# Attention values as stacked high and low columns, joined on VectorE a step later

### Which function is being tuned?

```python
q = (x @ wq).reshape(b, n, H, DH).transpose(0, 2, 1, 3)
k = (ctx @ wk).reshape(b, j, H, DH).transpose(0, 2, 1, 3)
v = (ctx @ wv).reshape(b, j, H, DH).transpose(0, 2, 1, 3)
sim = jnp.einsum('bhid,bhjd->bhij', q, k) * SCALE
sim = jnp.where(mask[:, None, None, :], neg, sim)
attn = jax.nn.softmax(sim, axis=-1)
out = jnp.einsum('bhij,bhjd->bhid', attn, v)
out = out.transpose(0, 2, 1, 3).reshape(b, n, INNER)
return out @ wo + bo
```

### Which lines change?

A value tile now holds, for each head, 64 high columns and 64 low columns side by side. `attend` multiplies it by the low and by the high probabilities, and each head has its own 256 columns of PSUM: partitions 0 to 63 hold the sum over the high values, partitions 64 to 127 the cross part over the low values. ScalarE copies the cross part of both heads to SBUF, VectorE adds it to the high part in two additions (`join_pair`, one step later), ScalarE makes the high half of the sum and GpSimd, no longer VectorE, the low half. In TensorE's step the value matmuls move behind the output projection and the extra work. On ScalarE and VectorE the extra bank (values, rows) is split at the end of its own step, no longer at the start of the next one, and ScalarE copies the first head's transposed probabilities ahead of the exponentials. The two memsets of the padded tiles are gone. The diff without the semaphores' declarations and a renamed buffer:

```diff
...
              for n, k in enumerate(KINDS)}
         stage = at("stage", 64 * KB, [P, 4 * WCOLS])
         PT = at("probs_t_hi", 104 * KB, [P, 2, 2, ST, S], F32R), at("probs_t_lo", 112 * KB, [P, 2, 2, ST, S], F32R)
-        VP = at("vpad_hi", 120 * KB, [P, 2, ST, HG, P], F32R), at("vpad_lo", 128 * KB, [P, 2, ST, HG, P], F32R)
+        VS = at("v_stack", 120 * KB, [P, 2, ST, HG, 2, DH], F32R)
+        cross, joined = at("cross", 128 * KB, [DH, 2, S]), at("joined", 130 * KB, [P, 2, S])
         QK = at("qk_hi", 136 * KB, [P, 2, 2, S], F32R), at("qk_lo", 144 * KB, [P, 2, 2, S], F32R)
         OT = at("heads_t_hi", 140 * KB, [P, 4, S], F32R), at("heads_t_lo", 148 * KB, [P, 4, S], F32R)
         SM = at("scores", 152 * KB, [P, 2, ST, S])
...
             def both(ap):
                 return ap.unsqueeze(1).to_broadcast([P, ST, D])
 
+            def lo_of_pair(i):
+                pool.wait_ge(o_hi, i + 1)
+                wait(pool, out_done, i - 3)
+                pool.tensor_tensor(OT[1][:, i % 4, :], joined[:, i % 2, :], OT[0][:, i % 4, :].bitcast(F32),
+                                   ALU.subtract).then_inc(o_lo, 1)
+
             def norm_input(u):
                 pool.wait_ge(xstat_ready, u + 1)
                 norm_rows(0, rows[u % RING], rows[u % RING]).then_inc(qrow_ready, 1)
...
                 if i + 1 < NPAIR:
                     normalise(i + 1, 0)
                     normalise(i + 1, 1)
+                if i >= 2:
+                    lo_of_pair(i - 2)
                 split_late(i)
                 if p == 0:
                     residual(u)
...
                     norm_output(u - 1)
                 if p == 5 and u >= 1:
                     affine_output(u - 1)
+            lo_of_pair(NPAIR - 2)
+            lo_of_pair(NPAIR - 1)
             for i in range(NPAIR, NPAIR + 4):
                 split_late(i)
             bias_rows(0)
...
             def attend(i):
                 g, p = i // 2, i % PAIRS
                 pe.wait_ge(pj_lo, EVENT[("v", g)] + 1)
-                wait(pe, o_lo, i)
+                wait(pe, joined_ready, i)
                 for h in range(2):
                     pe.wait_ge(t_lo, 2 * i + h + 1)
                     for j in range(ST):
-                        last = product(pe, ps_pv[:, 0:S], tuple(v[:, g % 2, j, 2 * (i % 2) + h, :] for v in VP),
-                                       tuple(x[:, i % 2, h, j, :] for x in PT), h == 0 and j == 0, h == 1 and j == ST - 1)
+                        v = VS[:, g % 2, j, 2 * (i % 2) + h, :, :].rearrange("p s d -> p (s d)")
+                        for x in (PT[1], PT[0]):
+                            last = pe.matmul(ps_pv[:, h * S:(h + 1) * S], v, x[:, i % 2, h, j, :], start=h == 0 and j == 0 and x is PT[1],
+                                             stop=j == ST - 1 and x is PT[0], skip_group_check=True)
                 last.then_inc(pv_done, 1)
 
             def output(i):
...
                     transpose_probs(i, 1)
                 if i + 2 < NPAIR:
                     project_qk(i + 2)
-                if 1 <= i <= NPAIR:
-                    attend(i - 1)
                 if i >= 4 and i % 2 == 0:
                     output(i - 4)
                     output(i - 3)
                 extra = extra_event(i)
                 if extra is not None:
                     {"v": project_v, "xq": transpose_rows, "xc": transpose_ctx, "h": transpose_first}[extra[0]](extra[1])
+                if 1 <= i <= NPAIR:
+                    attend(i - 1)
                 if i >= NPAIR - 1:
                     up_dense(0, i - (NPAIR - 1))
             transpose_step(1)
...
                 else:
                     down(step, range(FC))
 
-        def vpad_half(vp, g, odd):
-
-            return vp[:, g % 2, :, odd:HG:2, DH * odd:DH * odd + DH]
-
-        def v_half(bank, odd):
-            return bank[:, :].rearrange("p (t h d) -> p t h d", t=ST, d=DH)[:, :, odd:HG:2, :]
+        def v_part(g, s):
+
+            return VS[:, g % 2, :, :, s, :].rearrange("p t h d -> p (t h) d")
+
+        def v_rows(bank):
+            return bank[:, :].rearrange("p (a d) -> p a d", d=DH)
 
         def flat(ap):
             return ap.rearrange("p a b -> p (a b)")
...
                 bank = ps_pj[m % 2]
                 act.wait_ge(pj_done, m + 1)
                 if kind == "v":
-                    if k == 0:
-                        act.wait_ge(pad_ready, 2)
                     wait(act, pv_done, 2 * (k - 1))
-                    for odd in range(2):
-                        last = act.activation(vpad_half(VP[0], k, odd), v_half(bank, odd), ACT.Copy)
+                    last = act.activation(v_part(k, 0), v_rows(bank), ACT.Copy)
                 elif kind == "qk":
                     wait(act, s_done, 2 * (k - 1))
                     last = act.activation(flat(QK[0][:, k % 2, :, :]), bank[:, :], ACT.Copy)
...
                 wait(act, pv_done, i - 1)
                 act.activation(flat(PT[0][:, i % 2, h, :, :]), ps_t[h][:, :], ACT.Copy).then_inc(t_hi, 1)
 
+            def cross_of_pair(i):
+                act.wait_ge(pv_done, i + 1)
+                act.activation(flat(cross[:, :, :]), ps_pv[DH:P, :], ACT.Copy).then_inc(cross_ready, 1)
+
             def hi_of_pair(i):
-                act.wait_ge(pv_done, i + 1)
+                act.wait_ge(joined_ready, i + 1)
                 wait(act, out_done, i - 3)
-                act.activation(OT[0][:, i % 4, :], ps_pv[:, 0:S], ACT.Copy).then_inc(o_hi, 1)
+                act.activation(OT[0][:, i % 4, :], joined[:, i % 2, :], ACT.Copy).then_inc(o_hi, 1)
 
             early(0)
             early(1)
...
             early(4)
             exps(0, 0)
             exps(0, 1)
+            hi_of_bank(extra_event(-1))
             for i in range(NPAIR):
-                extra = extra_event(i - 1)
-                if extra is not None:
-                    hi_of_bank(extra)
+                extra = extra_event(i)
+                hi_of_probs(i, 0)
                 if i + 1 < NPAIR:
                     exps(i + 1, 0)
-                hi_of_probs(i, 0)
-                if i + 1 < NPAIR:
                     exps(i + 1, 1)
                 if i + 2 < NPAIR:
                     hi_of_bank(("qk", i + 2))
                 hi_of_probs(i, 1)
+                if extra is not None:
+                    hi_of_bank(extra)
+                if i >= 2:
+                    hi_of_pair(i - 2)
                 if i >= 1:
-                    hi_of_pair(i - 1)
+                    cross_of_pair(i - 1)
                 if i == 2 * PAIRS:
                     act.wait_ge(wg_in, 16)
                     act.activation(WG[0][:, :], flat(wg_raw[:, :, :]), ACT.Copy).then_inc(wg_split, 1)
...
                         act.wait_ge(raw_in[k], 16 * (load + 1))
                     act.activation(hi, src, ACT.Copy).then_inc(w_hi, 1)
 
+            hi_of_pair(NPAIR - 2)
             gelu_dense(0)
+            cross_of_pair(NPAIR - 1)
             hi_of_pair(NPAIR - 1)
             for step in range(STEPS):
                 e = HP * step
...
                 bank = ps_pj[m % 2]
                 dve.wait_ge(pj_hi, m + 1)
                 if kind == "v":
-                    for odd in range(2):
-                        last = dve.tensor_tensor(vpad_half(VP[1], k, odd), v_half(bank, odd),
-                                                 vpad_half(VP[0], k, odd).bitcast(F32), ALU.subtract)
+                    last = dve.tensor_tensor(v_part(k, 1), v_rows(bank), v_part(k, 0).bitcast(F32), ALU.subtract)
                 elif kind == "qk":
                     last = dve.tensor_tensor(flat(QK[1][:, k % 2, :, :]), bank[:, :], flat(QK[0][:, k % 2, :, :]).bitcast(F32),
                                              ALU.subtract)
...
                 dve.tensor_tensor(flat(PT[1][:, i % 2, h, :, :]), ps_t[h][:, :], flat(PT[0][:, i % 2, h, :, :]).bitcast(F32),
                                   ALU.subtract).then_inc(t_lo, 1)
 
-            def lo_of_pair(i):
-                dve.wait_ge(o_hi, i + 1)
-                dve.tensor_tensor(OT[1][:, i % 4, :], ps_pv[:, 0:S], OT[0][:, i % 4, :].bitcast(F32),
-                                  ALU.subtract).then_inc(o_lo, 1)
+            def join_pair(i):
+
+                dve.wait_ge(cross_ready, i + 1)
+                wait(dve, o_lo, i - 1)
+                for h in range(2):
+                    last = dve.tensor_tensor(joined[h * DH:(h + 1) * DH, i % 2, :], ps_pv[0:DH, h * S:(h + 1) * S], cross[:, h, :], ALU.add)
+                last.then_inc(joined_ready, 1)
+
 
             def residual_sum(u):
                 dve.wait_ge(out_done, PAIRS * (u + 1))
...
                 join()
 
             dve.memset(hin[:, :, :, :], 0.0).then_inc(zero_ready, 1)
-            for vp in VP:
-                dve.memset(vp[:, :, :, :, :].rearrange("p a b c d -> p (a b c d)").bitcast(F32), 0.0).then_inc(pad_ready, 1)
             input_stats(0)
             early(0)
             early(1)
...
```

(20 more changed lines are left out.)

### What did one profiled run look like?

How to read it: one execution, slowest core, us unless ns; L and a number is a source line. 1 busy time by engine, 2 the same in 40 slices (tenths; PEclk the granted TensorE clock), 3 DMA queues, 4 the chain that set the end, 5 groups by cost and what they waited for, 6 DMA issues and landing times.

```text
span 1380.7 us, 32853 instructions
## 1 busy us (share of the span) xinstructions
PE 1345.9 (97%) x11598; PEld 1298.6 (94%) x11598; DVE 966.5 (70%) x2677; ACT 814.7 (59%) x2212; POOL 530.7 (38%) x913
## 2 busy tenths in 40 slices
PE   4999999999999999999999998999999999999999
PEld 3899999999998999999999998999999999999998
DVE  5777777777787777777777775544437777777754
ACT  3666666666666666666666664543226666566532
POOL 3644444535457434434434467776140000000040
PEclk9999999999999999999999999999999999999999
DMA  5060000000000005000000100110045666656621
GB/s 175 2 249 17 8 10 17 17 2 17 25 2 24 25 1 177 25 1 25 24 2 24 33 2 31 47 32 9 1 168 168 205 191 209 213 191 207 198 69 62
DMA packets 65185, 100.30 MB, mean 73 GB/s; under 512 B 4736, under 2 KB 53504, under 8 KB 65024
## 3 DMA queue, kind: packets, MB, share of 16 engines
q1 hardware_dynamic: 63488, 94.00, 20.7%
q0 software_dynamic: 1536, 4.20, 0.9%
HBM read 81.93 MB, written 16.25 MB: 71 GB/s over the span
## 4 chain that ended last, share of the span: by engine, by line
PE 89%; POOL 5%; DVE 2%; issue 2%; ACT 2%; DVEq 0%; ACTq 0%; POOLq 0%
PE ps_pj L47 10%; PE ps_pj L48 10%; PE ps_pj L49 10%; PE ps_t L797 9%; PE ps_s L787 7%; PE ps_pv L49 6%; PE ps_pv L47 6%; PE ps_pv L48 6%; PE ps_s L47 4%; PE ps_aux L47 4%; PE ps_aux L48 4%; PE ps_aux L49 4%; PE ps_s L49 4%; PE ps_s L48 4%; PE ps_t L830 1%
## 5 line engine op out<-in xcount | busy, mean ns | idle before, releaser
L555 POOL TENSOR_SCALAR probs<-probs,inv 128x256 f32<-128x256 f32 x512 | 240.5, 483 | 389.2 <-DVE inv L1227 388.9
L1028 ACT ACTIVATE probs<-scores,nb 128x256 f32<-128x256 f32 x512 | 254.9, 499 | 227.8 <-DVE nb L1217 213.2
L1217 DVE CUSTOM_DVE_ANT_0 scores<-ps_s,maskf 128x256 f32<-128x256 f32 x512 | 187.0, 421 | 65.0 <-PE ps_s L787 63.9
L1231 DVE TENSOR_TENSOR probs_t_lo<-ps_t,probs_t_hi 128x512 fp32r<-128x512 f32 x256 | 175.6, 686 | 13.9 <-ACT probs_t_hi L1035 2.6
L1089 ACT ACTIVATE gelu<-ps_pj 128x512 f32<-128x512 f32 x92 | 55.0, 598 | 188.9 <-PE ps_pj L49 188.9
L797 PE MATMUL ps_t<-ident,probs 128*128 128x128 f32 x1024 | 142.6, 282 | 12.1 <-POOL probs L555 12.1
L1277 DVE TENSOR_TENSOR ps_s<-ps_s,gelu 128x512 f32<-128x512 f32 x92 | 64.4, 700 | 126.1 <-PE ps_s L49 126.0
L1035 ACT ACTIVATE probs_t_hi<-ps_t 128x512 fp32r<-128x512 f32 x256 | 148.1, 578 | 3.3 <-PE ps_t L797 3.3
L47 PE MATMUL ps_pv<-probs_t_hi,vpad_lo 128*128 128x256 f32 x512 | 145.5, 284 | 0.0
L48 PE MATMUL ps_pv<-probs_t_lo,vpad_hi 128*128 128x256 f32 x512 | 145.2, 284 | 0.0
L49 PE MATMUL ps_pv<-probs_t_hi,vpad_hi 128*128 128x256 f32 x512 | 145.2, 284 | 0.0
(11 more groups left out here) (228 smaller groups left out, 4692.6 us busy)
## 6 DMA issues: line engine op xcount, KB each, us to landing
raw<-in_L_ffn_W SPq DMA_DIRECT2D x45, 1024.0 KB, 5.0
slot_rows<-hin SPq DMA_DIRECT2D x5, 768.0 KB, 7.3
xin<-slot_rows SPq DMA_DIRECT2D x15, 256.0 KB, 6.2
slot_out<-hin SPq DMA_DIRECT2D x15, 256.0 KB, 6.0
rows<-in_x SPq DMA_DIRECT2D x8, 256.0 KB, 2.8
after_self<-rows SPq DMA_DIRECT2D x8, 256.0 KB, 2.1
rows<-after_self SPq DMA_DIRECT2D x8, 256.0 KB, 2.7
cin<-in_ctx SPq DMA_DIRECT2D x8, 256.0 KB, 3.0
```

Source lines behind the costliest of these rows:

```text
L555: last = pool.tensor_scalar(PR[:, h, t, :], PR[:, h, t, :], inv[:, h, t:t + 1], 1.0, ALU.mult, ALU.mult)
L1028: last = act.activation(PR[:, h, t, :], SM[:, h, t, :], ACT.Exp, bias=nb[:, h, t:t + 1], scale=-1.0, accum_out=sums[:, h, t:t + 1])
L1217: last = dve.tensor_tensor_reduce(SM[:, h, t, :], ps_s[h][:, t * S:(t + 1) * S], maskf[:, i // PAIRS % 2, :], -SCALE, -LOWEST, ALU.add, AL ...
L1231: dve.tensor_tensor(flat(PT[1][:, i % 2, h, :, :]), ps_t[h][:, :], flat(PT[0][:, i % 2, h, :, :]).bitcast(F32), ALU.subtract).then_inc(t_l ...
```

### How long did it take before?

| | before |
|---|---|
| median of three runs (lowest to highest) | 1381.85 us (1380.88 to 1383.39) |
| profiled execution, its time and its span | 1382.5 us, 1380.7 us |
| TensorE matmul busy | 1345.9 us, 97% |
| VectorE busy | 966.5 us, 70% |
| ScalarE busy | 814.7 us, 59% |
| GpSimd busy | 530.7 us, 38% |
| TensorE's share of the chain that ended last | 89% |
| mean granted TensorE clock, as a share of full speed | 0.996 |

### What did the forecast say?

TensorE was taken to bound the attention: 0.48 us less a step, 61 us over 128 pairs, less 13 us for late steps, leaves 48 us. So 1381.85 - 48 = 1334 us, range 1317 to 1362.

### Did it help?

New time over old: 0.9607, so faster.

The changed kernel takes 1327.33 us (median, 1326.86 to 1330.67); the kernel before, run beside it, takes 1382.64 us. The ratio is 0.9607, with a 95% interval of 0.9597 to 0.9617: 3.9% faster, some 55 us.

The account below looks back on a forecast made before the run.

Parts of the forecast that it names:

- TensorE sets the pace of an attention step: Attention stretch: TensorE busy 240.00 of 240.00 us; its step of 6.36 us would become 5.88 us.
- four of twelve value matmuls: TensorE's step, per pair: 4 x 0.12 = 0.48 us removed, 61 us over 128 pairs, all on the path.
- its rival: Cycle from scores to next scores no longer fits beside the joins: VectorE paces at 6.45 us, near 1393 us; slower 0.08.
- 5.20 forecast: VectorE's busy time per attention step, with the added work: from 4.86 to about 5.20 us, under TensorE's 5.88.
- 4.72 forecast: ScalarE's busy time per attention step, with the added work: from 4.23 to about 4.72 us, under TensorE's 5.88.
- The allowance for late steps: Steps with extra VectorE work: low half of next queries and keys late, TensorE waits; 0.1 us a step, 13 us over 128.

### Why was the prediction right?

The prediction was 1334 us with a range of 1317 to 1362; the measured time is 1327.33.

**What bounds.** It said that TensorE sets the pace of an attention step, and that four of twelve value matmuls, at 0.12 us each, come off that path. A plain step went from 6.23 to 5.76 us, and TensorE stayed busy for 239.33 of 240.00 us in the stretch from 60 to 300 us. This is the main cause of the gain: 0.48 us in each of the 125 intervals between two blocks of scores that hold value matmuls, 60 us.

**What gives it room.** The prediction added the new work to the busy time of VectorE and ScalarE, found both below TensorE's step, and allowed 0.1 us a step for steps with extra work. That the dependent work might not fit into a step it named as its rival, without adding that work up. The sums were good: 210.44 us busy in 240 at eight steps in 46.7 us is 5.1 us a step on VectorE (5.20 forecast), 196.43 us is 4.8 on ScalarE (4.72 forecast). But a sum of busy times does not show that the work fits, and this was the weak step. With the same matmuls and the same added work in the old order the kernel took 1389.81 us, slower than the 1382.9 of the kernel before beside it, though VectorE was busy for only 195.57 of the 240 us from 60 to 300. A ring of dependent work bounds it there: maxima, exponentials, split of queries and keys, join, and the next maxima, 6.08 us in a plain step and 6.7 to 7.0 with extra work. That is the rival that the prediction named (the cycle no longer fits beside the joins, 6.45 us a step, 1393 us); measured were 6.46 us a step. The prediction did not work its 6.45 out, so that the two agree is luck. And the forecast itself held by the order that came with the change, which the prediction had not weighed. The new order takes two pieces out of that ring: the join goes behind the maxima, and a ScalarE copy that takes 0.48 us of the engine no longer stands between the exponentials. With the join moved back to its own step and the value matmuls ahead of the output projection, but ScalarE's new order kept, the kernel took 1381.6 us.

**The orders belong together.** With the join a step later and the value matmuls ahead of the output projection it took 1417.59 us: TensorE then waits for the join of the pair before, 51.5 us between 60 and 700 us, because the sums have a single bank of PSUM. With the value matmuls last in TensorE's step the join is done some 1.4 us before they begin. The join in its own step with the value matmuls last was not run, nor were the smaller moves one by one (the extra split at the end of a step, the first probabilities' copy ahead of the exponentials, the low half on GpSimd). And the new order with the old twelve matmuls took 1380.24 us, so the order gains 2 to 3 us alone. Neither part gives the 55 us without the other: the four matmuls are the gain, and the order lets them count.

**The allowance for late steps.** The prediction took 0.1 us a step, 13 us, for steps where VectorE has extra work. Too much: from the first to the last block of scores the traces show 810.3 us before and 757.5 after, 52.8 us less where 60 were to be had, so 7.2 us were lost, 0.06 us a step. About 3.3 of them lie at the change of layers, where first VectorE and then GpSimd is the queue (weights to split, output rows, and on GpSimd the new subtraction of 741 ns), which the prediction had not counted, and some 2.0 in the first ten steps, where the pipeline fills. Where it had expected the loss, little came: six steps with row statistics lost 0.2 to 0.5 us each, about 1.5 in all, and steps with a value split alone lost nothing (5.76 us).

**What was left out.** The padded tiles needed two memsets of 1.76 us at VectorE's start. The prediction did not mention them; they stood on the chain ahead of the first row statistics, and putting them back into the changed kernel cost 4.2 us in the medians and 3.3 in the spans. The start became 4.3 us shorter in the traces: with the memsets put back the first scores came 3.36 us later, so that 0.95 us are not theirs. These lie in the first projection, whose matmuls stood 0.21 us apart for longer before; no run shows why. Behind the attention the traces show 1.7 us lost (551.5 us from the last scores to the end before, 553.2 after), for which no experiment was made. The account by spans: 52.8 + 4.3 - 1.7 = 55.4 us, and 1380.7 - 1325.3 = 55.4.

**How much further.** With four more value matmuls taken out, those that stream the low probabilities, the kernel took 1302.12 us: 25 us less, not another 61. That is a single run. The ring through VectorE and ScalarE is the next bound, at about 5.43 us for a plain step, and TensorE waited 20.4 us for the low half of queries and keys between 60 and 700 us.

The price of 0.12 us for a matmul of 256 columns was taken from the chain, not from the 284 ns of its own record. The Trainium skill's page "TensorE: Matmul & The Clock Gate", in the section "Back-to-back issue gap", says that in a stream of weight loads and matmuls the spacing is set by both, and gives 262 cycles for 256 columns alone, an estimate of 109 ns at 2.4 GHz. This trace, at a granted clock of 1.00, shows 120 ns, a little above that estimate; whether the weight loads make the difference, no run here shows.

### What carries over to other kernels?

Taking work from the engine that sets the pace pays only as far as the rings through the other engines stay shorter than its new step: add up the dependent chain from one use of a buffer to the next, in program order, beside the busy shares. A step that hands its result on through one buffer has two ends to place, the producer late in its engine's step and the consumer behind what the ring needs first; look at both together: with the consumer moved and the producer left early, this kernel took 1417.59 us, with both left 1381.6, with both moved 1327.33. And look at what the removed data structure cost at the start, where its memsets stood on the chain.

### What did the runs show of the hardware?

An addition on VectorE over 64 partitions and 256 columns takes as long as a subtraction over 128 partitions and 256 columns: 415 ns both, so the two joins of half the partitions take 0.84 us together. This fits the Trainium skill's page "VectorE: DVE Perf Modes", section "Why `tensor_reduce` can't reduce along partition axis", where each of the 128 partitions is a lane of its own. That empty lanes save nothing is what the two equal times show.

On GpSimd, a subtraction of 128x256 took 741 ns, more than half of the 1287 ns of a two-operand instruction on 128x512.
